# Another order of work between the last attention units and the expert blocks

### What does this kernel compute?

```python
h = tokenizer(x)                      # [32, 92, 128]: window projection, GELU, layer norm
h = h + attention(layernorm(h))       # 8 heads of 64, causal, decayed q and k, no softmax
xt = layernorm(h).reshape(-1, 128)    # 2944 tokens
logits = xt @ router_w.T + router_b   # 16 experts
topk_p, topk_i = lax.top_k(softmax(logits), 2)
gates = scatter(topk_p, topk_i)
for e in range(16):
    y = gelu(xt @ w1[e].T + b1[e]) @ w2[e].T + b2[e]     # hidden width 512
    out = out + y * gates[:, e]
return h + out
```

### Which lines change?

On TensorE, blocks 2 to 4 are turned earlier, `hidden` and `outputs` of blocks 0 to 3 are interleaved with routing, attention of unit 31 and projection of set 7 go to banks 4 and 7, and six products of ones come before `outputs(3)`. ScalarE applies GELU to blocks 0 to 2 before the exponentials of sets 6 and 7, which now stand together between two table loads, and copies the early table. VectorE prepares blocks 0 to 4 earlier and writes the gates of sets 6 and 7 after the marks (`picks`, `running`) of both. SyncE stores one pad after each of the loads of blocks 13 to 28, where it stored two after each of eight loads (18 to 25).

```diff
-                if EARLY + 5 <= j < EARLY + 5 + EXPERTS // 2:
-                    for e in range((j - EARLY - 5) * 2, (j - EARLY - 4) * 2):
-                        pad_tail(sp, e)
+                if j < EARLY + EXPERTS:
+                    pad_tail(sp, j - EARLY)
...
             score(UNITS - 1)
-            attend(UNITS - 2)
-            attend(UNITS - 1)
+            attend(UNITS - 2, bank[2])
+            attend(UNITS - 1, bank[4])
             pe.wait_ge(e_done, UNITS)
             turn_block(0)
-            project_out(GROUPS - 1)
+            turn_block(1)
+            project_out(GROUPS - 1, bank[7])
             pe.wait_ge(experts_in, 48)
             pe.wait_ge(qT_done, UNITS)
-            turn_block(1)
             hidden(0)
+            turn_block(2)
+            hidden(1)
+            turn_block(3)
             turn_rows(GROUPS - 2)
+            outputs(0)
             route(GROUPS - 2, bank[3][:, MOST * TILE:])
-            hidden(1)
+            hidden(2)
+            turn_block(4)
             pe.wait_ge(logits_done, GROUPS - 1)
             turn_rows(GROUPS - 1)
-            pe.wait_ge(oT_done, UNITS)
             rank(GROUPS - 2)
             route(GROUPS - 1, bank[3][:, MOST * TILE:])
-            turn_block(2)
+            outputs(1)
+            hidden(3)
+            outputs(2)
+            turn_block(5)
+            hidden(4)
             rank(GROUPS - 1)
-            outputs(0)
-            for j in range(2, 5):
-                block_step(j)
+            keep_warm(6)
+            outputs(3)
+            block_step(5)
             pe.wait_ge(blk_at_done, 2)
             find_blocks(bank[3])
-            for j in range(5, BLOCKS + 1):
+            for j in range(6, BLOCKS + 1):
                 block_step(j)
...
+            def keep_warm(n):
+                for _ in range(n):
+                    pe.matmul(bank[0][:, 0:D], ones[:], ones[:], start=True, stop=True)
...
-            for m in range(UNITS - 3, UNITS):
-                copy_out(m)
+            copy_out(UNITS - 3)
+            act.preload_act_table_set("gelu_and_others")
+            copy_out(UNITS - 2)
+            copy_out(UNITS - 1)
             norm_rows(GROUPS - 2)
+            act.wait_ge(packed_done, 1)
+            gelu_block(0)
             copy_turned(GROUPS - 2)
-            copy_rows(GROUPS - 2)
-            exp_logits(GROUPS - 2)
             norm_rows(GROUPS - 1)
+            gelu_block(1)
             copy_turned(GROUPS - 1)
             copy_ranks(GROUPS - 2)
-            copy_rows(GROUPS - 1)
+            copy_rows(GROUPS - 2)
+            gelu_block(2)
+            act.preload_act_table_set("natural_log_exp_and_others")
+            exp_logits(GROUPS - 2)
             exp_logits(GROUPS - 1)
             act.preload_act_table_set("gelu_and_others")
-            act.wait_ge(packed_done, 1)
-            gelu_block(0)
             copy_ranks(GROUPS - 1)
-            for j in range(1, BLOCKS):
+            gelu_block(3)
+            copy_rows(GROUPS - 1)
+            for j in range(4, BLOCKS):
                 gelu_block(j)
...
             prepare(0)
+            prepare(1)
             residual(GROUPS - 1)
-            prepare(1)
+            prepare(2)
+            prepare(3)
             best_experts(GROUPS - 2)
-            choose(GROUPS - 2)
+            choose(GROUPS - 2, False)
+            prepare(4)
+            weigh(0)
+            best_experts(GROUPS - 1)
             place_rows(GROUPS - 2)
-            best_experts(GROUPS - 1)
-            choose(GROUPS - 1)
-            prepare(2)
+            choose(GROUPS - 1, False)
+            weigh(1)
+            for s in range(GROUPS - 2, GROUPS):
+                sum_exps(s)
+                turn_sums(s)
+                write_gates(s)
             place_rows(GROUPS - 1)
             tails()
-            weigh(0)
-            block_step(2)
+            weigh(2)
             count_late()
-            block_step(3)
+            prepare(5)
+            weigh(3)
             find_late()
```

More of the change, by code:

```diff
@@ L252, in build @@
         logits = sb("logits", [128, MOST, EXPERTS], stack=phase_2)
-        shifted = sb("shifted", [128, MOST, EXPERTS + 2], stack=phase_2)
-        expd = sb("expd", [128, MOST, EXPERTS + 2], stack=phase_2)
+        shifted = [sb(f"shifted{u}", [128, MOST, EXPERTS + 2], stack=phase_2) for u in range(2)]
+        expd = [sb(f"expd{u}", [128, MOST, EXPERTS + 2], stack=phase_2) for u in range(2)]
         exp_sum = sb("exp_sum", [128, MOST], stack=phase_2)
@@ L795, in turn_rows @@
                 pe.wait_ge(xm_done, s + 1)
-                pe.wait_ge(h2_done, GROUPS if s == GROUPS - 2 else s + 1)
+                pe.wait_ge(h2_done, s + 1)
                 for k in range(len(tiles(s))):
@@ L799, in turn_rows, with attend @@
                 mm.then_inc(xmT_ps, 1)
-            def attend(m):
+            def attend(m, dst):
                 pe.wait_ge(attn_done, m + 1)
@@ L806, in attend @@
                     pe.wait_ge(normed_done, GROUPS)
-                if m > 0:
+                if 0 < m < UNITS - 1:
                     pe.wait_ge(oT_done, m)
@@ L812, in attend, with project_out @@
                         h0 = (2 * (m % CHUNKS) + hd) * DH
-                        mm = pe.matmul(bank[2][hd * DH:(hd + 1) * DH, t], v[m // CHUNKS % 2][:, b, h0:h0 + DH],
+                        mm = pe.matmul(dst[hd * DH:(hd + 1) * DH, t], v[m // CHUNKS % 2][:, b, h0:h0 + DH],
                                        attnT[m % 2][:, hd, t], start=True, stop=True)
                 mm.then_inc(av_done, 1)
-            def project_out(s):
+            def project_out(s, dst):
                 pe.wait_ge(oT_done, (s + 1) * CHUNKS)
@@ L822, in project_out @@
                     pe.wait_ge(xsT_done, GROUPS)
[L823 to L826, removed]
+                if 0 < s < GROUPS - 1:
+                    pe.wait_ge(xmT_done, s)
                 for k, t in enumerate(tiles(s)):
@@ L829, in project_out @@
                     for i in range(CHUNKS):
-                        mm = pe.matmul(bank[3][:, tile_cols(k)], oT[:, i, first:first + TILE], ow[:, i * D:(i + 1) * D], start=i == 0,
+                        mm = pe.matmul(dst[:, tile_cols(k)], oT[:, i, first:first + TILE], ow[:, i * D:(i + 1) * D], start=i == 0,
                                        stop=i == CHUNKS - 1)
@@ L865, in unit @@
                 if has_unit(n - 2):
-                    attend(n - 2)
+                    attend(n - 2, bank[2])
                 if c == 2 and has_set(g - 1):
-                    project_out(g - 1)
+                    project_out(g - 1, bank[3])
                 if n == UNITS - 2:
@@ L1082, in copy_out @@
                 for a, first, size in in_ring(m // CHUNKS * GT, GT):
-                    ins = act.activation(oT[:, m % CHUNKS, first:first + size], bank[2][:, a:a + size], ACT.Copy)
+                    ins = act.activation(oT[:, m % CHUNKS, first:first + size], bank[4 if m == UNITS - 1 else 2][:, a:a + size], ACT.Copy)
                 ins.then_inc(oT_done, 1)
@@ L1100, in exp_logits, with keep_early @@
                 act.wait_ge(shifted_done, s + 1)
-                act.activation(expd[:, 0:k, :], shifted[:, 0:k, :], ACT.Exp).then_inc(exp_done, 1)
+                act.activation(expd[s % 2][:, 0:k, :], shifted[s % 2][:, 0:k, :], ACT.Exp).then_inc(exp_done, 1)
+            def keep_early():
+                act.wait_ge(table_ps, 1)
+                act.activation(early_row[:], bank[5][0:1, 0:128], ACT.Copy).then_inc(table_done, 1)
+                act.activation(early_packed[:], bank[5][0:1, 128:256], ACT.Copy).then_inc(packed_done, 1)
             def norm_rows(s):
@@ L1133, in unit @@
                     norm_rows(g - 1)
+                if n == UNITS - 1:
+                    keep_early()
             tokenizer_and_attention(step, start, unit, late)
@@ L1364, in residual @@
                 h = h_all[:, set_tiles(s), :]
-                dve.tensor_tensor(h, bank[3][:, 0:n * TILE].rearrange("p (k d) -> p k d", k=n), h, ALU.add).then_inc(h2_done, 1)
+                dve.tensor_tensor(h, bank[7 if s == GROUPS - 1 else 3][:, 0:n * TILE].rearrange("p (k d) -> p k d", k=n), h, ALU.add).then_inc(h2_done, 1)
                 dve.wait_ge(h2_done, s + 1)
@@ L1393, in best_experts @@
                 top = top8[:, 0:n, 0:1]
-                dve.tensor_tensor(shifted[:, 0:n, 0:EXPERTS], logits[:, 0:n, :], top.to_broadcast([128, n, EXPERTS]), ALU.subtract)
-                dve.tensor_tensor(shifted[:, 0:n, EXPERTS:EXPERTS + 2], top8[:, 0:n, 0:2], top.to_broadcast([128, n, 2]),
+                dve.tensor_tensor(shifted[s % 2][:, 0:n, 0:EXPERTS], logits[:, 0:n, :], top.to_broadcast([128, n, EXPERTS]), ALU.subtract)
+                dve.tensor_tensor(shifted[s % 2][:, 0:n, EXPERTS:EXPERTS + 2], top8[:, 0:n, 0:2], top.to_broadcast([128, n, 2]),
                                   ALU.subtract).then_inc(shifted_done, 1)
@@ L1399, in best_experts, with sum_exps, turn_sums, write_gates @@
```

(67 more changed lines are left out.)

### What does the profiler show before the change?

The page is one execution under the profiler, slowest core; times in us unless marked ns, Lnnn a source line. Parts: engine busy times, 40 slices in busy tenths (PEclk is TensorE's granted clock), DMA queues, the critical chain, the costliest instruction groups (busy, mean ns, idle before and its releaser), DMA issues.

```text
span 416.5 us, 10191 instructions
## 1 busy us (share of the span) xinstructions
PE 373.2 (90%) x3207; PEld 333.8 (80%) x3207; DVE 288.1 (69%) x917; ACT 232.9 (56%) x596; POOL 155.4 (37%) x187
## 2 busy tenths in 40 slices
PE   8999999987999989898999999769999799999920
PEld 8898999865787868686877767669998799999920
DVE  3768888668867767696969699667555466555616
ACT  4647675586656565656647372455565455655610
POOL 0154433322002032251616152777654344554520
PEclk9999999998999999999999999969999999999975
DMA  7998400010993000010101000342733233211029
GB/s 266 387 329 347 164 2 2 1 28 2 393 411 119 2 29 17 20 41 21 40 19 41 20 33 22 86 110 64 239 90 97 80 95 81 63 47 30 14 85 349
DMA packets 24783, 44.64 MB, mean 107 GB/s; under 512 B 4231, under 2 KB 17450, under 8 KB 24092
## 3 DMA queue, kind: packets, MB, share of 16 engines
q1 hardware_dynamic: 19980, 35.68, 25.3%
q0 software_dynamic: 3456, 6.16, 4.5%
q10 hardware_dynamic: 1296, 2.16, 1.4%
HBM read 33.74 MB, written 11.22 MB: 108 GB/s over the span
## 4 chain that ended last, share of the span: by engine, by line
PE 55%; DVE 10%; DMA 9%; issue 8%; ACT 6%; SPq 6%; POOL 3%; DVEq 0%; ACTq 0%; POOLq 0%
PE sim L903 9%; PE bank L892 9%; PE bank L649 6%; PE bank L651 6%; PE bank L650 6%; DMA x_raw<-x_dram 6%; PE bank L830 5%; PE sim L790 5%; PE bank L813 3%; DMA results<-yg,xb 2%; SPq L462 2%; DVE log_sum L1346 2%; SPq L463 2%; DMA y<-results 2%; PE bank L744 1%
## 5 line engine op out<-in xcount | busy, mean ns | idle before, releaser
L1145 ACT ACTIVATE hT<-bank,col 128x128 f32<-128x128 f32 x244 | 69.8, 369 | 53.8 <-PE bank L892 53.8
L1731 POOL DMA_INDIRECT results<-yg,xb x61 | 60.0, 984 | 54.4 <-DVE yg L1592 47.8
L903 PE MATMUL sim<-w_all,hT 128*128 x488 | 67.8, 283 | 0.7 <-ACT hT L1145 0.7
L892 PE MATMUL bank<-xbT,w_blk 128*128 128x128 f32 x488 | 65.3, 277 | 0.3 <-DVE xbT L1582 0.3
L903 PEld LDWEIGHTS sim<-w_all,hT 128*128 128x128 f32 x488 | 59.9, 193 | 1.4 <-issue 1.0
L1702 POOL DMA_INDIRECT sorted_rows<-xm,place_u x46 | 45.5, 990 | 40.3 <-DVE place_u L1441 27.9
L892 PEld LDWEIGHTS bank<-xbT,w_blk 128*128 128x128 f32 x488 | 60.0, 194 | 0.5 <-DVE xbT L1582 0.5
L1592 DVE SCALAR_TENSOR_TENSOR yg<-sim,xb,b_gated 128x128 f32<-128x128 f32 x61 | 21.4, 351 | 42.6 <-PE sim L903 41.6
L1346 DVE TENSOR_TENSOR_SCAN log_sum<-log_growth,const 128x372 f32<-128x372 f32 x32 | 30.3, 946 | 25.4 <-ACT log_growth L1043 25.4
L649 PE MATMUL bank<-x_hi,tw_hi 128*128 128x368 f32 x128 | 44.4, 347 | 0.6 <-DVE x_lo L1303 0.4
L651 PE MATMUL bank<-x_hi,tw_lo 128*128 128x368 f32 x128 | 42.6, 333 | 0.0
(11 more groups left out here) (191 smaller groups left out, 763.7 us busy)
## 6 DMA issues: line engine op xcount, KB each, us to landing
x_raw<-x_dram SPq DMA_DIRECT2D x14, 744.0 KB, 12.5
w_all<-w_dram SPq DMA_DIRECT2D x2, 4096.0 KB, 17.8
xb<-sorted_rows SPq DMA_DIRECT2D x61, 65.0 KB, 1.8
y<-results SPq DMA_DIRECT2D x6, 256.0 KB, 5.8
x_raw<-x_dram SPq DMA_DIRECT2D x4, 372.0 KB, 5.8
h_run<-h_rows SPq DMA_DIRECT2D x1, 1472.0 KB
h_rows<-h_all SPq DMA_DIRECT2D x7, 192.0 KB, 2.0
sorted_rows<-pad SPq DMA_DIRECT2D x16, 65.0 KB
```

The costliest lines, as they stand in the source:

```text
L892: mm = pe.matmul(hidden_at(j, f), w1_blk[j % 2][:, f * 128:(f + 1) * 128], xbT[j % 2][:], start=True, stop=True)
L903: mm = pe.matmul(bank[6 + j % 2][:, 0:D], hT[j % 2][:, f * BLOCK:(f + 1) * BLOCK], w2_all[:, bass.ds(e * FF + f * D, D)], start=f == 0, st ...
L1145: ins = act.activation(hT[j % 2][:, f * BLOCK:(f + 1) * BLOCK], hidden_at(j, f), ACT.Gelu, bias=b1_all[:, bass.ds(e * FFC + f, 1)])
L1731: pool.indirect_dma_start(results, bass.IndirectOffsetOnAxis(ap=xb[slot_of(j)][:, D:D + 1].bitcast(U32), axis=0), yg[slot_of(j)][:], None, ...
```

### What were the times without the change?

| what | before |
|---|---|
| time, median of 3 | 418.98 us |
| time of the profiled execution / its span | 418.34 / 416.5 us |
| TensorE busy, share of the span | 373.2 us, 90% |
| VectorE / ScalarE / GpSimd busy | 69% / 56% / 37% |
| TensorE busy, 270 to 280 us | 6.51 of 10 us, granted clock 0.66 |
| TensorE busy, 290 to 300 us | 10.00 of 10 us, granted clock 1.00 |
| TensorE busy, 320 to 330 us | 7.04 of 10 us, granted clock 1.00 |
| TensorE busy, 330 to 390 us | 60 of 60 us, granted clock 1.00 |

### What was expected?

Late loads bound TensorE until block 28, then TensorE sets the pace: of about 6 us of lead from the drain some 1.5 are left, giving 417.5 us, range 414.4 to 420.0.

### Did it help?

The kernel now needs 0.76% more time.

The changed kernel takes 421.63 us (median of 20 executions, 420.27 to 423.91) where the kernel before takes 419.31 us in the same comparison (416.3 to 421.62): a ratio of 1.0076, 95% interval 1.0054 to 1.0099. It is slower, by 2.3 us going by the medians and 3.2 going by the ratio.

What follows compares the result with a forecast made beforehand.

Steps and rivals of the forecast that it cites:

- TensorE would be kept fed in the drain: In the drain, where TensorE idled 2.45 us for marks and 0.73 for the first GELU: outputs(3) ends some 6 us sooner.
- the first late load would be late by about 4 us: Gates of set 6 at about 275.5 us, its first scatter about 4 us later, block 13's load from 288.58 to 292.7.
- the pairs of load and pad set the pace: After 15 pairs of 2.3 us and h_run's load, block 28 is issued at about 327.7, turned at 329.5 instead of 331.0.
- the way to the other side: With 2.5 us a pair and TensorE's clock lost behind h_run, block 28 comes 1.5 us later than before: 420.5 us.
- one pad a load takes away the late starvation: SyncE's late loads: 3.5 us each with two pads from 300.77 to 325.36 us before, now 2.3 us with one pad.
- The table load of 1.28 us: On ScalarE, the exponentials of sets 6 and 7 now wait for three GELUs and a table load of 1.28 us.

### Why was the prediction wrong?

The prediction was 417.5 us, 1.5 us less than before, for a first gain of TensorE of which the late loads would leave a rest. Measured were 421.63 against 419.31 us, ratio 1.0076 (1.0054 to 1.0099).

**The main cause.** In the rearranged drain, what the first scatter of set 6 needs comes late. Its rows' places are written at 273.64 instead of 270.96 us, mainly since VectorE now does work for blocks 0 and 4 and for set 7 first, and its gates at 276.13 instead of 268.89 us, since they are written after three GELUs, a table load and the marks of both sets. No row of those sets can be scattered without both, and no block from 13 on can be loaded before twelve scatters in a row have landed. The first scatter moved from 271.41 to 277.07 us, the first late load from 288.58 to 294.63, and TensorE, which had gained 2.2 us, ran into the end of what was loaded. It stood 4.99 us before block 17, then ran three groups of eight products at 1.8 to 1.9 us instead of 1.06, and turned block 28 3.4 us later than before, where the spans differ by 3.5. Two runs show that the late scatters do this: with the new drain alone on the kernel before, the time rose to 422.34 us (ratio 1.0092, 1.0042 to 1.0143), and with the old drain and only the scatters held back (by 6.8 us, where the change makes 5.9) to 424.10 (1.0133, 1.0068 to 1.0198). In the one trace of the latter, 3.2 us are lost with the late loads; another 3.8 are lost ahead of them, in a drain that ran late before the hold, so this run shows the direction and not the size.

**That TensorE would be kept fed in the drain: right in kind, too large.** Predicted was a lead of some 6 us at the end of `outputs(3)`. What follows it on TensorE starts at 280.05 us against 283.99, a lead of 3.9 us, and block 8 was turned 2.2 us sooner. VectorE's preparation of block 5 stood behind other work, and TensorE waited 0.9 us for it.

**That the first late load would be late by about 4 us: right in kind, too small.** Predicted were gates at 275.5 us and the load at 292.7. The exponentials ended at 274.2 us, but VectorE had the choice of set 7 and a weighing in front of the gates; they were written at 276.13 us, the scatter began 0.9 us behind them at 277.07, and the load went out at 294.63, 6.05 us later than before. That term was 1.9 us short, and block 28 could for that alone not be turned before 331.4 us (issued at 329.60, some 1.8 us to land), about the 331.1 of the kernel before. The prediction also put all of the lateness on the exponentials. With the gates of set 6 worked out without them (which gives other numbers) the scatter began only 1.7 us sooner, at 275.33, because the places were ready only at 273.87.

**The step that failed: that from the first late load on the pairs of load and pad set the pace, so block 28 is turned at 329.5 us.** The pairs kept their pace, 2.2 us. But the sum counted the load of h_run (the rows of h that only the additions at the end read) as one more issue, with its transfer at nothing, though the prediction itself named it as part of the way to the other side (2.5 us a pair and a lost clock behind h_run, 420.5 us). That transfer of 1472 KB keeps its place after block 16, and with late loads nothing is in store when it starts. Block 17, issued 2.3 us behind it, landed after 6.37 us where 1.9 is the median. With h_run issued after block 45 instead, the stall and the half clock were gone, block 28 came 2.0 us sooner, and the kernel took 419.63 us (ratio 1.0033, 1.0009 to 1.0057). So of the 5.0 us between the predicted and the measured turn of block 28, 1.9 are the late start and at least 2.0 this collision. The rest, 1.1 us, is not told apart: even with h_run moved, block 28 was issued at 328.65 us and turned 3.9 us later, where the sum had 1.8. The Trainium skill (DMA: Bandwidth & Descriptors, section "Queues, rings and completion order") says that on each DMA engine the descriptors of one ring are consumed in ring order. The trace agrees: block 17 landed at 310.44 us, 0.9 us after the large load that was issued ahead of it on the same queue.

**That one pad a load takes away the late starvation: right, and lost.** On the kernel before, the pads alone took the 3.2 us of waiting for blocks 24 to 26 away and gave 415.75 us (ratio 0.9937, 0.9901 to 0.9974). With the late loads they gain little or nothing: 1.0076 with them and 1.0092 without, in overlapping intervals. They put h_run and block 17 further back in the queue, to where TensorE has caught up: the wait for block 17 is 4.99 us with them and 1.82 without, and the 3.20 us before block 22 that they take away make up for that.

**The table load of 1.28 us** was taken rightly from the trace. The Trainium skill (ScalarE: Activation LUTs, section "What ACT_TABLE_LOAD costs") gives about 1283 ns for it and about 1380 ns of drain beside it. The first agrees, and the second this trace doesn't show: the load began 0.02 us after the GELU ended, and the exponential 0.01 us after the load. For this kernel the measured 1.28 us decides.

**What stays open.** No run had the new drain with scatters as early as in the kernel before. Working out the gates of set 6 without the exponential moved the first late load by only 0.6 us (420.11 us, ratio 1.0049, 1.0014 to 1.0084). Whether the new drain pays once gates and places are early is therefore not shown. Nor is it shown what TensorE's lead is worth: with the old drain, the scatters held and the new pads the kernel took 422.91 us, 1.3 more than the changed one, but its first late load also stood 3.1 us later.

### What carries over to other kernels?

Before work is moved ahead of a small step on a busy engine, follow that step's output to its last reader: here the places and the gates of one set, steps of 0.17 us each on VectorE, held twelve scatters and every load behind them, and what TensorE had gained in the drain, 2.2 us at block 8, was lost by block 17. A large transfer that nobody needs soon belongs where the consumers have blocks in store; the same place in the queue cost TensorE no wait where block 17 was issued 8.0 us before it was needed, and some 2 us at block 28 where nothing was in store. Parts of a change that act on the same queue are to be timed apart: one part here was worth 2.1 us by itself and nothing that stands clear of the noise beside the other.

### What was not expected of the hardware?

- A load of 65 KB lands in 1.9 us in the median, but with no large transfer beside it too it can take up to 3.4 us (1.7 to 3.4 in the kernel with h_run late), which gave TensorE waits of 1.40 and 1.73 us where landings of 1.9 us would have left none.
- After two waits of nearly the same length (4.99 and 5.12 us), TensorE ran three groups of eight products at or near half clock in one execution (1.92, 1.91 and 1.78 us) and two in another (1.91 and 1.65 us); the difference is about 1 us of the span. A wait of 3.20 us in a third was also followed by two slow groups (1.92 and 1.51 us).
